# Reordering the preparation of an attention and mixture-of-experts layer: order of loads, of ScalarE's copies, of the norms, and the engine of the gates

### What does this kernel compute?

```
mod = (silu(c) @ wmod).reshape(4, 6, 1, -1)
sa, ca, ga, sb, cb, gb = (mod[:, i] for i in range(6))
ga = (2 * (ga >= 0) - 1) * maximum(abs(ga), 0.25)
gb = (2 * (gb >= 0) - 1) * maximum(abs(gb), 0.25)
h = layernorm(x) * (1 + ca) + sa
x = x + ga * attention(h, Wq, Wk, Wv, Wo)        # rotary q and k, softmax(q k / sqrt(8)) v
h = layernorm(x) * (1 + cb) + sb
x = x + gb * mixture_of_experts(h)               # h + weighted sum of 2 of 8 experts
```

### Which lines change?

- x of batch 1 is loaded ahead of the weights, and x of batch 2 ahead of the rotary table.
- After the stores of batch 0 only operand set 0 is loaded; set 1 is loaded after the stores of batch 2, set 2 at the start of `attend`.
- ScalarE copies the turned rows of batch b+1 ahead of v of batch b, and normalizes batch b+2 ahead of the casts of batch b. Halves of batch 1 are normalized between the copies of batch 0's turned rows.
- VectorE makes statistics and shifts earlier, and modulates the second half of batch 0 in GpSimd's place.
- GpSimd sets two of the three operand sets to minus one in VectorE's place.
- The gates and 1 + cb leave VectorE in `prepare`: GpSimd makes them in `attend`, ahead of step 0, in another form (the larger of the gate and 0.25 where it is not negative, plus the smaller of it and -0.25 where it is), eight operations of which seven go over 128x1024 elements.

The diff, cut to its core:

```diff
@@ prepare, SyncE
             for n, half in enumerate(HALF):
                 sp.dma_start(k["x"][:, 0, half], x_rows[:, 0, half]).then_inc(first_x_in[n], 16)
+            sp.dma_start(k["x"][:, 1], x_rows[:, 1]).then_inc(x_in[0], 16)
             for dst, src in ((wq, t["wq_t"]), (wk, t["wk_t"]), (wv, t["wv_t"])):
                 sp.dma_start(dst[:], src).then_inc(weights_in, 16)
-            sp.dma_start(k["x"][:, 1], x_rows[:, 1]).then_inc(x_in[0], 16)
+            sp.dma_start(k["x"][:, 2], x_rows[:, 2]).then_inc(x_in[1], 16)
             sp.dma_start(rope[:], t["rope"]).then_inc(rope_in, 16)
-            for b in range(2, B):
-                sp.dma_start(k["x"][:, b], x_rows[:, b]).then_inc(x_in[b - 1], 16)
+            sp.dma_start(k["x"][:, 3], x_rows[:, 3]).then_inc(x_in[2], 16)
...
-            for g in range(SETS):
-                load_set(sp, k, g)
-            for b in range(1, B):
-                store_parts(sp, k, b)
+            load_set(sp, k, 0)
+            store_parts(sp, k, 1)
+            store_parts(sp, k, 2)
+            load_set(sp, k, 1)
+            store_parts(sp, k, 3)
@@ prepare, GpSimd
-            for b in range(B):
-                norm_scale(b)
-                modulate(b)
+            minus_ones(0)
+            minus_ones(1)
+            norm_scale(0)
+            norm_scale(1)
+            modulate(0, (0,))
+            norm_scale(2)
+            modulate(1, (0, 1))
+            norm_scale(3)
+            modulate(2, (0, 1))
+            modulate(3, (0, 1))
@@ prepare, ScalarE
             copy_mod(0)
-            norm_rows(0)
+            norm_rows(0, 0)
+            norm_rows(0, 1)
             for b in range(1, B):
                 copy_mod(b)
+            for c in range(2):
+                turned_rows(0, c)
+                norm_rows(1, c)
...
             for b in range(B):
-                if b:
-                    act.wait_ge(v_ps_ready, b)
-                for c in range(2):
-                    act.wait_ge(h_t_ps_ready, 2 * b + c + 1)
-                    act.copy(h_t[:, c * BANK:(c + 1) * BANK],
-                             ps_t[:, c * BANK:(c + 1) * BANK]).then_inc(h_t_ready, 1)
-                if b + 1 < B:
-                    norm_rows(b + 1)
+                if b + 2 < B:
+                    norm_rows(b + 2, 0)
+                    norm_rows(b + 2, 1)
...
+                if b + 1 < B:
+                    turned_rows(b + 1, 0)
+                    turned_rows(b + 1, 1)
                 act.wait_ge(v_ps_ready, b + 1)
                 act.copy(v_of[:, b], ps_v[:].rearrange("p (t g f) -> p g t f", t=NT, g=GROUPS)).then_inc(v_taken, 1)
@@ prepare, VectorE
             norm_variance(0)
-            minus_ones(0)
+            norm_variance(1)
...
             norm_shift(0)
-            minus_ones(1)
...
-            norm_variance(1)
+            norm_variance(2)
+            norm_shift(1)
+            dve.wait_ge(xn_ready, 2)
+            link(dve.tensor_tensor(xm[:, HALF[1]], xn[:, HALF[1]], k["mod"][:, 0, 1, :].unsqueeze(1).to_broadcast(shape), ALU.mult))
+            dve.sem_inc(first_xm_ready, 1)
+            dve.tensor_tensor(h[:, HALF[1]], xm[:, HALF[1]], k["mod"][:, 0, 0, :].unsqueeze(1).to_broadcast(shape), ALU.add).then_inc(first_h_ready, 1)
...
-            norm_shift(1)
-            minus_ones(2)
+            norm_shift(2)
+            for r in range(2):
+                dve.memset(k["k_set"][2][ROW_TILE * r + 32:ROW_TILE * (r + 1), :, :].bitcast(F32), MINUS_ONES)
+            norm_variance(3)
             for b in range(B):
...
-                if b + 2 < B:
-                    norm_variance(b + 2)
-                if b:
+                if b == 0:
+                    norm_shift(3)
+                else:
                     dve.wait_ge(part_stored[2], stored_by(b, 2))
...
-                if b + 2 < B:
-                    norm_shift(b + 2)
-                if b == 0:
...
@@ attend, SyncE
+            load_set(sp, k, 2)
             negated_rows(0)
@@ attend, GpSimd
             split_max(0)
             split_max(1)
+            route.gates(k["mod"])
@@ route_on_pool
+    def gates(mod):
+        gate = mod[:].rearrange("p b (u s) d -> p (b u) s d", u=2)[:, :, 2, :]
+        at_least, at_most, sign = r.gated, r.xn, r.h_t[:].rearrange("p (t d) -> p t d", d=D)
...
+        for out, bound, sign_op in ((at_least, (0.25, ALU.max), ALU.is_ge), (at_most, (-0.25, ALU.min), ALU.is_lt)):
+            pool.tensor_scalar(out[:], gate, bound[0], None, bound[1]).then_inc(r.pool_step, 1)
+            pool.tensor_scalar(sign, gate, 0.0, None, sign_op).then_inc(r.pool_step, 1)
+            pool.wait_ge(r.pool_step, r.pool_steps.more(2))
+            link(pool.tensor_tensor(out[:], out[:], sign, ALU.mult))
+        link(pool.tensor_tensor(gate, at_least[:], at_most[:], ALU.add))
+        one_c = mod[:].rearrange("p b (u s) d -> p b u s d", u=2)[:, :, 1, 1, :]
+        link(pool.tensor_scalar(one_c, one_c, 1.0, None, ALU.add))
```

More of the change, by code:

```diff
@@ L199, in prepare @@
         rope = sb("rope", [P, S])
-        g_sign = sb("g_sign", [P, B * 2, D])
-        g_size = sb("g_size", [P, B * 2, D])
         stats = sb("stats", [P, B, NT, 6])
@@ L222, in prepare @@
         zeros_ready = sem("zeros_ready")
-        constants_ready = sem("constants_ready")
+        ones_set = sem("ones_set")
         silu_cb_ready = sem("silu_cb_ready")
@@ L230, in prepare @@
         xn_ready = sem("xn_ready")
-        xm_ready = sem("xm_ready")
-        h_ready = sem("h_ready")
+        xm_ready, first_xm_ready = sem("xm_ready"), sem("first_xm_ready")
+        h_ready, first_h_ready = sem("h_ready"), sem("first_h_ready")
         h_t_ps_ready, h_t_ready = sem("h_t_ps_ready"), sem("h_t_ready")
@@ L238, in prepare, with by_pool @@
         HALF = [slice(0, NT // 2), slice(NT // 2, NT)]
+        def by_pool(b, n):
+            return 2 * b + n if b else 1
         x_rows = t["x"].rearrange("b (t p) d -> p b t d", p=P)
@@ L276, in norm_scale, with modulate @@
                 pool.tensor_tensor(scale[:, b], var_eps[:, b], k["rsqrt_exp"][:], ALU.pow).then_inc(scale_ready, 1)
-            def modulate(b):
+            def modulate(b, halves):
                 shape = [P, NT // 2, D]
                 pool.wait_ge(mod_ready, b + 1)
-                for n, half in enumerate(HALF):
+                for n in halves:
+                    half = HALF[n]
                     pool.wait_ge(xn_ready, 2 * b + n + 1)
@@ L284, in modulate @@
                                        ALU.mult).then_inc(xm_ready, 1)
-                    pool.wait_ge(xm_ready, 2 * b + n + 1)
+                    pool.wait_ge(xm_ready, by_pool(b, n))
                     if b:
@@ L289, in modulate, with minus_ones @@
                                        ALU.add).then_inc(h_ready, 1)
-            pool.memset(k["v_grp"][0][:], 0.0).then_inc(zeros_ready, 1)
-            pool.memset(k["v_grp"][1][:], 0.0).then_inc(zeros_ready, 1)
-            for b in range(B):
-                norm_scale(b)
-                modulate(b)
+            def minus_ones(i):
+                for r in range(2):
+                    pool.memset(k["k_set"][i][ROW_TILE * r + 32:ROW_TILE * (r + 1), :, :].bitcast(F32),
+                                MINUS_ONES).then_inc(ones_set, 1)
+                    pool.wait_ge(ones_set, 2 * i + r + 1)
+            for i in range(2):
+                pool.memset(k["v_grp"][i][:], 0.0).then_inc(zeros_ready, 1)
+            pool.wait_ge(zeros_ready, 2)
+            minus_ones(0)
[8 more added lines that the diff above has]
+            modulate(3, (0, 1))
             pool.memset(k["zero_rows"][:], 0.0).then_inc(ident_zeroed, 1)
@@ L312, in copy_mod, with norm_rows @@
                     act.copy(mod[:, at:at + 3 * D], ps[b][:, half * BANK:half * BANK + 3 * D]).then_inc(mod_copied, 1)
-            def norm_rows(b):
+            def norm_rows(b, n):
                 act.wait_ge(shift_ready, b + 1)
-                for n in range(2):
-                    if b:
[L318 to L322, removed]
+                if b == 1 and n == 1:
+                    act.wait_ge(first_xm_ready, 1)
+                elif b:
+                    act.wait_ge(xm_ready, by_pool(b - 1, n))
+                for i in range(n * NT // 2, (n + 1) * NT // 2):
+                    ins = act.activation(xn[:, i, :], k["x"][:, b, i, :], ACT.Identity,
+                                         bias=shift[:, b, i:i + 1], scale=scale[:, b, i:i + 1])
+                ins.then_inc(xn_ready, 1)
@@ L324, in _, with turned_rows @@
+            def turned_rows(b, c):
+                if b:
+                    act.wait_ge(v_ps_ready, b)
+                act.wait_ge(h_t_ps_ready, 2 * b + c + 1)
+                act.copy(h_t[:, c * BANK:(c + 1) * BANK],
+                         ps_t[:, c * BANK:(c + 1) * BANK]).then_inc(h_t_ready, 1)
             copy_mod(0)
-            norm_rows(0)
+            norm_rows(0, 0)
+            norm_rows(0, 1)
             for b in range(1, B):
```

(45 more changed lines are left out.)

### What did one profiled run look like?

The page is one execution under the profiler, slowest core; times in us unless marked ns, Lnnn a source line. Parts: engine busy times, 40 slices in busy tenths (PEclk is TensorE's granted clock), DMA queues, the critical chain, the costliest instruction groups (busy, mean ns, idle before and its releaser), DMA issues. The chain is left out here.

```text
span 1002.0 us, 17987 instructions
## 1 busy us (share of the span) xinstructions
PE 871.9 (87%) x5950; PEld 352.4 (35%) x5950; DVE 783.9 (78%) x1058; ACT 742.3 (74%) x1636; POOL 347.0 (35%) x649
## 2 busy tenths in 40 slices
PE   6554799999999899899989989998998859998991
PEld 3330122222222222222222222231222159998991
DVE  5959899999998988999898899989886117643386
ACT  5550488888888888888888888888887846666661
POOL 5522000000002452161235226133522616477573
PEclk9775599999999999999999999999999979999996
DMA  5671032240330000071000001100000112223553
GB/s 139 239 282 75 1 144 74 107 172 33 145 123 31 25 33 2 33 226 41 10 25 33 1 33 38 40 13 22 1 1 2 44 41 59 59 65 83 134 149 93
DMA packets 60378, 71.80 MB, mean 72 GB/s; under 512 B 9949, under 2 KB 42212, under 8 KB 60288
## 3 DMA queue, kind: packets, MB, share of 16 engines
q1 hardware_dynamic: 55456, 61.82, 18.9%
q0 software_dynamic: 4544, 8.44, 2.6%
q10 hardware_dynamic: 288, 0.40, 0.1%
HBM read 30.08 MB, written 41.06 MB: 71 GB/s over the span
## 5 line engine op out<-in xcount | busy, mean ns | idle before, releaser
L895 DVE TENSOR_REDUCE half_max<-ps_max 128x2 f32<-128x1024 f32 x512 | 601.8, 1218 | 64.9 <-PE ps_max L711 60.3
L826 ACT ACTIVATE probs<-ps_scores 128x512 f32<-128x512 f32 x1024 | 540.2, 604 | 93.6 <-PE ps_scores L732 91.9
L745 PE MATMUL ps_ctx<-probs,v_grp 128*32 128x512 f32 x2048 | 273.7, 606 | 0.7 <-ACT probs L826 0.7
L732 PE MATMUL ps_scores<-q_set,k_set 51*128 51x512 bf16 x1024 | 261.0, 387 | 12.9 <-ACT probs L826 8.6
L711 PE MATMUL ps_max<-k_set,q_set 48*128 48x512 bf16 x1024 | 187.9, 395 | 48.1 <-DVE half_max L895 34.7
L732 PEld LDWEIGHTS ps_scores<-q_set,k_set 51*128 51x128 bf16 x1024 | 68.8, 93 | 324.5 <-ACT probs L826 296.6
L1534 ACT ACTIVATE hid<-ps_up,w_tile 128x128 f32<-128x128 f32 x312 | 88.9, 367 | 48.1 <-PE ps_up L1701 47.9
L638 POOL CAST max_parts<-row_max 128x16 bf16<-128x16 f32 x32 | 6.3, 196 | 307.8 <-DVE row_max L903 307.4
L1502 POOL DMA_INDIRECT y_rows<-y,slots_in x78 | 89.9, 1152 | 65.8 <-DVE y L1571 50.1
L711 PEld LDWEIGHTS ps_max<-k_set,q_set 48*128 48x128 bf16 x1024 | 50.4, 95 | 147.0 <-DVE half_max L895 131.3
L1701 PE MATMUL ps_up<-slots_t,w_tile 128*128 128x128 f32 x624 | 84.6, 280 | 2.3 <-DVE w_tile L1565 2.3
(11 more groups left out here) (200 smaller groups left out, 624.1 us busy)
## 6 DMA issues: line engine op xcount, KB each, us to landing
slots<-zero_rows SPq DMA_DIRECT2D x43, 387.0 KB, 4.9
q_terms<-parts SPq DMA_DIRECT2D x24, 256.0 KB, 2.8
k_terms<-parts SPq DMA_DIRECT2D x24, 256.0 KB, 3.2
q_set<-q_terms SPq DMA_DIRECT2D x32, 192.0 KB
k_set<-k_terms SPq DMA_DIRECT2D x32, 192.0 KB
slots_in<-slots SPq DMA_DIRECT2D x78, 64.5 KB, 1.9
rows<-y_rows SPq DMA_DIRECT2D x16, 256.0 KB, 4.9
q_set<-max_rows SPq DMA_DIRECT2D x128, 3.0 KB
```

What stands on the lines that cost most here:

```text
L732: pe.matmul(bank[:], k_set[g % SETS][operand, u, tile * P:(tile + 1) * P], q_set[g % SETS][operand, u, c * BANK:(c + 1) * BANK], start=Tru ...
L745: ins = pe.matmul(ps_ctx[32 * head:32 * head + 32, :], v_grp[g % 2][:, tile, head, :], probs[:, s % RING, head, :], start=tile == 0, stop= ...
L826: act.activation(probs[:, s % RING, place, :], ps_scores[n % BANKS_S][:], ACT.Exp, scale=float(HD) ** -0.5).then_inc(slot_taken, 1)
L895: dve.reduce_max(half_max[tile // HT % 2][:, c, 2 * u:2 * u + 2, tile % HT], ps_max[n % 2][:].rearrange("p (r n) -> p r n", r=2), axis=AX. ...
```

### How fast was the old version?

| | |
|---|---|
| median of 3 runs | 1004.0 us (1003.14 to 1005.65) |
| the profiled execution | 1003.83 us, span 1002.0 us |
| VectorE busy | 783.9 us (78%) |
| ScalarE busy | 742.3 us (74%) |
| TensorE matmul busy | 871.9 us (87%) |
| GpSimd busy | 347.0 us (35%) |
| DMA | 71.80 MB, mean 72 GB/s |

### What happened to the run time?

Run time went down by 1.1%.

The changed kernel takes 993.37 us (median of 4, 992.48 to 993.82) against 1003.63 us (median of 4, 1003.14 to 1005.65) for the kernel before: a ratio of 0.9893, 95% interval 0.9876 to 0.991, 10.3 us less. The profiled execution took 992.48 us, with a span of 990.7 us.

The account below looks back on a forecast made before the run. Batches in the preparation, paced by their turned rows, were taken to hold back the attention: 9.1 us saved over two periods, less 0.3 for batch 0, is 8.8; 1004.0 - 8.8 + 0.2 for the gates = 995.4 us, range 991.0 to 999.8.

Parts of the forecast that it names:

- main mechanism: Preparation, ahead of the attention: batches paced by their turned rows get shorter periods, and the earlier attention start passes through.
- the sum: Whole kernel: 1004.0 us less 8.8 saved in the preparation plus 0.2 for the gates, giving 995.4 us.
- the two periods: Preparation, between ends of successive batches' turned-row copies: 16.0 and 17.7 us, each to become 12.3, saving 9.1 us.
- the second period: Preparation, turned rows ending 47.3 to 65.0: loses the cast's 5.69 us store wait and v's copy; 17.7 to 12.3 us.
- An attention that starts earlier ends earlier: Attention: VectorE reduces almost without a gap from the first score matmul, so an earlier start should pass to the end.
- Batch 0: Start of the preparation: gains nothing, as next batches' statistics and normalizing come ahead; 0.3 us taken off the saving.
- The first period: Preparation, turned rows ending 31.3 to 47.3: loses normalizing behind the casts and VectorE's gates; 16.0 to 12.3 us.
- rival for a slower end: Stores still pace the batches, batch 0 starts 2 us later, gates delay row maxima 2 us: 1008 us; slower 0.04.
- The copy of v: ScalarE in the second period: v's copy ahead of the turned rows is taken away; not sized separately.
- The last stretch: From batch 3's turned rows to the attention, 13.4 us before; the prediction gave no term for a change.
- The gates' cost: GpSimd in the attention's first steps: up to 19 us of work, with slack behind; 0.2 us charged.

### Why was the prediction right, and which terms were off?

The forecast was 995.4 us with a range of 991.0 to 999.8, and 993.37 was measured. It held in direction and range, and in its main mechanism; the gain was 10.3 us where the sum had 8.6. The term that was mis-sized is that of the two periods: 9.1 us saved were forecast, and 10.4 were measured. What the prediction had wrong about them is that after the change the engines alone would pace them.

**The main cause: operand loads stood in SyncE's queue ahead of the stores that everyone waited for.** The prediction said that in the second period the casts of batch 2 wait for stores queued behind three operand sets. It is shown from both sides. With the loads' order alone changed the kernel fell from 1003.9 to 999.4 us and the attention started at 73.69 us in place of 78.37. With every other part of the change made and the loads left where they were it took 1002.0 us and the attention started at 78.02. ScalarE's idle time ahead of the casts was 5.69 us before, all of it with the rotated q ready. In that kernel it was 14.30 us, 10.5 of them with q ready, and with the loads moved alone it was gone.

**Second cause, which needs the first: shorter work ahead of the casts.** The gates alone on GpSimd left the time at 1003.2 us (ratio 0.9996, 0.9983 to 1.0009): the wait for the stores grew by what VectorE saved, 5.69 to 7.67 us. On top of the moved loads they brought the attention forward by 1.1 us (73.69 to 72.55, one trace of each), and the rest of the reordering by 4.7 (to 67.87) in the first of two traced executions of the changed kernel, 3.3 (to 69.21) in the second. The prediction had added the terms of the two periods as if each stood alone; they came out nearly additive only because the change makes all parts.

**An attention that starts earlier ends earlier.** Right: from its first matmul to the end of the span were 923.6 us before and 922.8 after, and 921.5 to 926.3 over all ten traces, without a trend.

**Batch 0.** The prediction took off 0.3 us because the next batches' statistics come ahead; the turned rows of batch 1 came 0.4 us earlier. Mis-sized by 0.7.

**The first period.** Forecast 12.3 us, measured 12.8 in the first trace of the changed kernel and 11.6 in the second. GpSimd and VectorE slowed each other there. VectorE's two subtractions of `rest` lasted 3.54 us and GpSimd's product of 128x512 2.25 where they overlap, against 2.42 and 1.26 alone. VectorE's rows in the first trace, then GpSimd's:

```profile
...
38.09 3.54 DVE L435 TENSOR_TENSOR rest<-rot,parts 128x1024 f32<-128x1024 f32 x2
...
58.68 2.42 DVE L435 TENSOR_TENSOR rest<-rot,parts 128x1024 f32<-128x1024 f32 x2
...
```

```profile
...
12.56 1.26 POOL L287 TENSOR_TENSOR xm<-xn,mod 128x512 f32<-128x512 f32 x1 [0.55 <-ACT xn L339]
...
40.50 2.25 POOL L287 TENSOR_TENSOR xm<-xn,mod 128x512 f32<-128x512 f32 x1
...
```

In the second trace GpSimd was the one held up: its product `h`, beside the same two subtractions, took 2.36 us, and they kept their 2.42:

```profile
...
38.16 2.42 DVE L435 TENSOR_TENSOR rest<-rot,parts 128x1024 f32<-128x1024 f32 x2
...
39.35 2.36 POOL L292 TENSOR_TENSOR h<-xm,mod 128x512 f32<-128x512 f32 x1 [3.54 <-PE prep L468]
...
```

The 1.1 us that VectorE lost in the one trace and kept in the other is nearly all of the 1.2 us between the two first periods. The Trainium skill, on its page "GPSIMD Engine Reference", section "1. Specifications", says that GpSimd shares its SBUF interfaces with VectorE and names instructions of VectorE with two SBUF inputs among those that contend. These rows agree with it.

**The two periods together, the term that was mis-sized.** The prediction read 11.5 us a period from the last batch before and then set 12.3, because normalizing and v share ScalarE with the casts. Together the periods took 23.3 us in place of 24.6, and in another execution of the same kernel 23.5: the addition of 0.8 us a period was not there. In the first period the 3.19 us of normalizing and the 1.0 us of v's copy fit into the time in which ScalarE waits for the next rotated q: 0.78 us were still idle behind them. In the second period nothing is normalized, and the stores set its end. The casts of batch 2 start when the stores of batch 1 have read the buffer, at 48.63 and 48.92 us in the two executions, though the rotated q was ready at 48.0 and 46.8. The second execution:

```profile
...
41.57 1.07 ACT L347 COPY h_t<-prep 128x512 f32<-128x512 f32 x2
...
45.57 1.23 DVE L432 TENSOR_TENSOR rot<-prep,rope 128x1024 f32<-128x1024 f32 x1 [0.57 <-PE prep L477]
...
48.92 1.99 ACT L368 CAST parts<-rot 128x1024 bf16<-128x1024 f32 x2 [5.37 <-DVE rot L432]
...
```

(The bracket names the rotated k, which ends at 48.93; the first of the two casts reads q and has, beside q, only the stores to wait for.) So the 1.2 us that this execution gained in its first period were lost in the second, 11.8 us against 10.5. Both casts then run with hardly a wait between them, where before the last batch's second cast had waited 1.20 us for k. The prediction's way of reading a period, from a batch that waits for no store, came close to the sum in part by luck: what ends last there is still a store, as in its rival for a slower end, only 10 us earlier (the casts of batch 2 start at 48.6 in place of 58.6). The DMA engines' share, 0.89 between 40 and 60 us and 1.00 behind it, suggests that little more is to be had from faster engines alone; no run shows it.

**The copy of v.** The prediction named it as a part of the second period only. With v copied first again, and all else changed, the kernel took 995.1 us and the change 991.35 on the same chip, 3.8 us apart. In traces at a low clock it was 1.6 us of start (70.85 against 69.21); whether a higher clock in the other executions makes up the rest was not traced.

**The last stretch.** The prediction let it be; it grew by 0.3 us, although its engines were done sooner: VectorE's last part ended at 63.49, 9.3 us behind the turned rows of batch 3, and 11.7 behind them before. The queue took that back. Set 1's 0.8 MB stand ahead of the last stores, and the DMA engines are full:

```profile
...
60.00:67.80 7.80, 0.00 (x0) 0.00 (x0) 3.46 (x3) 2.98 (x3) 0.00 (x0) 0.71 1.00 382
...
```

```profile
...
56.33 1.48 SPq L168 DMA_DIRECT2D q_set<-q_terms  x2
...
59.34 1.42 SPq L184 DMA_DIRECT2D q_terms<-parts  x3
...
66.63 0.79 SPq L184 DMA_DIRECT2D k_terms<-parts  x1
...
```

The last store is issued at 67.4, 3.9 us behind the last part. With set 1 loaded in the attention the lag was 1.0 us and the last stretch took 12.5 us, against 13.7 and 14.7 in the two traces of the changed kernel, although TensorE's clock was low. Yet the time did not change measurably (992.64 us, ratio 0.9902 against 0.9893), for the two periods took 24.5 us in that trace. What faster engines and a shorter queue would give together is not settled by that run.

**TensorE's clock.** The prediction left it out. Between 40 and 60 us the granted clock was 0.72 of 2.4 GHz before (a mean of stretches at 1.2 and 2.4 GHz), and 0.91 and 0.74 in two executions after. At the lower of these the attention starts 1.3 us later (69.21 against 67.87), and 1.0 us of it lies in the last stretch, where the products of batch 3's q took 3.75 us and not 1.96. The Trainium skill says on its page "TensorE: Matmul & The Clock Gate", section "Part 1: The HAM clock gate", that the array is throttled unless it is active, and that the moment of the transition varies between runs. These two executions of one kernel agree with it in kind.

**The gates' cost.** Forecast 0.2 us, for up to 19 us of GpSimd in a place with slack. They took 20.1 us, the next split of row maxima still waited 3.36 us for VectorE, and the rest of the span was no longer than before. The split came 23.5 us after the gates began, where the prediction had put it some 17 us into the steps; had it stood 17 us behind their start, the gates would have made it some 3 us late, so the slack was larger than the prediction had reason to say. The rival of 1008 us, in which the stores pace the batches and the gates push the row maxima back, did not come about, though its first part holds for one place, the casts of batch 2.

### What carries over to other kernels?

SyncE's queue issues in the order of the program: operand loads issued ahead for later use delayed the stores on which the running stage waited. So put a load no earlier than its first reader needs it, and ahead of it the stores whose buffer is waited for. Work taken off an engine is worth nothing while another wait ends later; ask of each part of a change which wait it leaves last, and test it with and without the others. A period is read from a stretch in which nothing outside its chain is waited for, and once the chain is shorter, look again for what it then waits for: here it was the stores once more. Extra work on an engine costs nothing as long as it fits into a wait of that engine.

### What did the runs show of the hardware that was not expected?

- The clock that TensorE is granted in a stage with pauses differs between executions of one kernel: 0.91 and 0.74 between 40 and 60 us, four matmuls of q in 1.96 and 3.75 us, the attention's start at 67.87 and 69.21 us. A single trace is no proof of a difference of 1 to 2 us there.
- On GpSimd an operation of one tensor with a constant over 128x1024 f32 took 2.77 to 2.79 us (it read the gates in blocks of 128) and one of two tensors 2.36 to 2.44 us, with VectorE reading PSUM beside it.
- Issuing two stores of 256 KB cost SyncE 0.82 us at 29.93 us of the changed kernel, and 1.20 and 1.90 us after 62.5 us, with the DMA engines full in all three places (a share of 1.04 to 1.06, 400 to 407 GB/s). So the time of issue is not set by that share alone; what sets it was not tested.
- Beside VectorE's operations with two SBUF inputs, either engine can be the one that is held up: in one execution two subtractions took 3.54 us in place of 2.42, in another GpSimd's product 2.36 us in place of 1.27.
